# Layer norm, V and Q projection of the next tile moved into the tail of the attention tile before

## The edit

The layer norm of tile ti+1 and the transposes of its result are emitted between the second and the third group of heads of tile ti, in place of after its output projection. The V and Q projections move into a new function, `emit_vq`, that is emitted for tile ti+1 after the mixing of tile ti and before its transposes and output projection. V is now accumulated in `psA[:, 1024:2048]`, which the scores use until the last exponential, in place of psB; it waits for the transposed input and for the last exponential. Q waits for the mixing and, in its third and fourth chunk, for the evictions of V. The K projection waits for the evictions of Q, of the output projection of the tile before and for the gates of the tile before.

```diff
--- before.py
+++ after.py
@@ -292,6 +292,9 @@
         te_after_tile = {}
         te_projq_d = {}
         kg_evac_d = {}
+        exp_last_sc_d = {}
+        qv_evac_d = {}
+        sc_gate_d = {}
         ve_after_xuse = {}
         ve_after_x2 = {}
         ln1_done_d = {}
@@ -358,6 +361,73 @@
                      V(o_xn1 + tc * 1024, 1024)) for tc in range(QC)])
             xf_done_d[tj] = dtr[pj].n
 
+        def emit_vq(tj):
+            pj = tj % 2
+            slotj = (tj % NT) % 2
+            te_vq = {}
+            vev = {}
+
+            @block.tensor
+            def _(t, pj=pj, tj=tj):
+                t.wait_ge(dtr[pj].h, xf_done_d[tj])
+                if tj == 0:
+                    t.wait_ge(ve.h, init_ve)
+                else:
+                    t.wait_ge(sc.h, exp_last_sc_d[tj - 1])
+                ve0v = ve.n
+                for tc in range(QC):
+                    for og in range(2):
+                        if tc == 1:
+                            t.wait_ge(ve.h, ve0v + og + 1)
+                        reg = psA[:, 1024 + og * 512:1024 + (og + 1) * 512]
+                        for c in range(NCH):
+                            mm = t.matmul(reg,
+                                          V(o_XF + c * TILE + tc * 128, 128),
+                                          wv_(o_wv + c * 1024 + og * 512, 512),
+                                          start=(c == 0), stop=(c == NCH - 1))
+                        te_vq[("v", tc, og)] = I(te, mm)
+
+            @block.vector
+            def _(v, slotj=slotj):
+                for tc in range(QC):
+                    for og in range(2):
+                        v.wait_ge(te.h, te_vq[("v", tc, og)])
+                        vev[(tc, og)] = I(ve, v.tensor_copy(
+                            V(o_VR + (slotj * 2 + tc) * 1024 + og * 512, 512),
+                            psA[:, 1024 + og * 512:1024 + (og + 1) * 512]))
+
+            @block.tensor
+            def _(t, tj=tj):
+                if tj >= 1:
+                    t.wait_ge(ve.h, mix_done_d[tj - 1])
+                ve0q = ve.n
+                for oc in range(NCH):
+                    reg = psA[:, (oc % 4) * 512:(oc % 4) * 512 + 256]
+                    if oc >= 4:
+                        t.wait_ge(ve.h, ve0q + oc - 3)
+                    elif oc == 2:
+                        t.wait_ge(ve.h, vev[(1, 0)])
+                    elif oc == 3:
+                        t.wait_ge(ve.h, vev[(1, 1)])
+                    for c in range(NCH):
+                        mm = t.matmul(reg, wv_(o_wq + c * 1024 + oc * 128, 128),
+                                      V(o_XF + c * TILE, TILE),
+                                      start=(c == 0), stop=(c == NCH - 1))
+                    te_vq[("q", oc)] = I(te, mm)
+
+            @block.vector
+            def _(v):
+                for oc in range(NCH):
+                    v.wait_ge(te.h, te_vq[("q", oc)])
+                    reg = psA[:, (oc % 4) * 512:(oc % 4) * 512 + 256]
+                    v.tensor_copy(ar_t.ap()[0:64, o_QF + (2 * oc) * TILE:o_QF + (2 * oc + 1) * TILE],
+                                  reg[0:64, :])
+                    v.drain()
+                    v.tensor_copy(ar_t.ap()[0:64, o_QF + (2 * oc + 1) * TILE:o_QF + (2 * oc + 2) * TILE],
+                                  reg[64:128, :])
+                    I(ve, v.drain())
+            qv_evac_d[tj] = ve.n
+
         emit_ln1_xf(0)
 
         for ti in range(min(B * NT, DBG_A_TILES)):
@@ -383,61 +453,16 @@
                         x_in[b2, T2 * TILE:(T2 + 1) * TILE, :].rearrange(
                             "(tc p) f -> p tc f", p=128)), 16)
 
-
+            if ti == 0:
+                emit_vq(0)
             te_v = {}
 
             @block.tensor
-            def _(t, par=par, ti=ti):
-                t.wait_ge(dtr[par].h, xf_done_d[ti])
-                if ti == 0:
-                    t.wait_ge(ve.h, init_ve)
-                else:
+            def _(t, ti=ti):
+                t.wait_ge(ve.h, qv_evac_d[ti])
+                if ti >= 1:
                     t.wait_ge(ve.h, aof_done_d[ti - 1])
-                    t.wait_ge(ve.h, mix_done_d[ti - 1])
-                for tc in range(QC):
-                    if tc == 1:
-                        t.wait_ge(ve.h, ve.n + 2)
-                    for og in range(2):
-                        reg = psB[:, og * 512:(og + 1) * 512]
-                        for c in range(NCH):
-                            mm = t.matmul(reg,
-                                          V(o_XF + c * TILE + tc * 128, 128),
-                                          wv_(o_wv + c * 1024 + og * 512, 512),
-                                          start=(c == 0), stop=(c == NCH - 1))
-                        te_v[("v", tc, og)] = I(te, mm)
-                ve0q = ve.n + 2 * QC
-                for oc in range(NCH):
-                    reg = psA[:, (oc % 4) * 512:(oc % 4) * 512 + 256]
-                    if oc >= 4:
-                        t.wait_ge(ve.h, ve0q + oc - 3)
-                    for c in range(NCH):
-                        mm = t.matmul(reg, wv_(o_wq + c * 1024 + oc * 128, 128),
-                                      V(o_XF + c * TILE, TILE),
-                                      start=(c == 0), stop=(c == NCH - 1))
-                    te_v[("q", oc)] = I(te, mm)
-
-            @block.vector
-            def _(v, slot=slot):
-                for tc in range(QC):
-                    for og in range(2):
-                        v.wait_ge(te.h, te_v[("v", tc, og)])
-                        I(ve, v.tensor_copy(
-                            V(o_VR + (slot * 2 + tc) * 1024 + og * 512, 512),
-                            psB[:, og * 512:(og + 1) * 512]))
-                for oc in range(NCH):
-                    v.wait_ge(te.h, te_v[("q", oc)])
-                    reg = psA[:, (oc % 4) * 512:(oc % 4) * 512 + 256]
-                    v.tensor_copy(ar_t.ap()[0:64, o_QF + (2 * oc) * TILE:o_QF + (2 * oc + 1) * TILE],
-                                  reg[0:64, :])
-                    v.drain()
-                    v.tensor_copy(ar_t.ap()[0:64, o_QF + (2 * oc + 1) * TILE:o_QF + (2 * oc + 2) * TILE],
-                                  reg[64:128, :])
-                    I(ve, v.drain())
-            qv_evac = ve.n
-
-            @block.tensor
-            def _(t):
-                t.wait_ge(ve.h, qv_evac)
+                    t.wait_ge(sc.h, sc_gate_d[ti - 1])
                 ve0k = ve.n
                 for oc in range(NCH):
                     reg = psA[:, (oc % 4) * 512:(oc % 4) * 512 + 256]
@@ -513,6 +538,7 @@
                     dst = glgrT.ap()[:, qc * 32:(qc + 1) * 32].rearrange(
                         "p (g h) -> p h g", g=2)
                     sc_gate[qc] = I(sc, s.activation(dst, reg, AF.Sigmoid))
+            sc_gate_d[ti] = sc_gate[QC - 1]
 
             @block.tensor
             def _(t, T=T):
@@ -717,6 +743,8 @@
             mix_marks = {}
             kc_all = [2, 3] if n == 0 else [0, 1, 2, 3]
             for hf in range(4):
+                if hf == 2 and ti + 1 < B * NT:
+                    emit_ln1_xf(ti + 1)
                 te_sb = {}
                 sc_exp = {}
                 sregs = [psA[:, 1024:1536], psA[:, 1536:2048]]
@@ -805,6 +833,7 @@
                         I(te, mmA)
                         mix_marks[(hf, qc)] = I(te, mmB)
 
+            exp_last_sc_d[ti] = sc.n
 
             @block.vector
             def _(v, par=par):
@@ -831,6 +860,9 @@
                     I(ve, v.drain())
             mix_done = ve.n
             mix_done_d[ti] = mix_done
+
+            if ti + 1 < B * NT:
+                emit_vq(ti + 1)
 
             @block.sync
             def _(sy, par=par):
@@ -869,9 +901,6 @@
                     I(ve, v.drain())
             aof_done = ve.n
             aof_done_d[ti] = aof_done
-
-            if ti + 1 < B * NT:
-                emit_ln1_xf(ti + 1)
 
             @block.sync
             def _(sy, par=par):
```

## The program it belongs to

```python
x = x + attn(layernorm(x))
x = x + ffn(layernorm(x))

# attn
Q, K, V = x @ wq, x @ wk, x @ wv                    # 16 heads of 64
local = softmax(mask(Q K^T / 8)) V                  # causal window of 256
GQ, GK, GV = x @ wgq, pool(x @ wgk), pool(x @ wgv)  # 8 heads, 64 pooled positions
rem = softmax(mask(GQ GK^T / 8)) GV @ r_out_w
out = (sigmoid(Q.gate_local) * local + sigmoid(Q.gate_remote) * rem) @ w_out

# ffn: three times
h = h + qlora(gelu(layernorm(qlora(h))))            # 4-bit weights, dequantised, rank-32 correction
```

## Baseline

| | |
|---|---|
| time, median of 2 runs | 4541.31 us (4534.12 to 4548.51) |
| time of the profiled execution | 4496.31 us |
| its span, slowest core | 4494.8 us (cores: 4485.3 to 4494.8) |
| granted TensorE clock, all cores | 0.729 to 0.731 |
| TensorE matmul busy | 2569.4 us (57%) |
| VectorE busy | 1982.5 us (44%) |
| ScalarE busy | 1009.7 us (22%) |
| share of the chain that ended last: PE, DVE, issue, ACT, DMA | 42%, 26%, 9%, 9%, 6% |

### Profiler output for the unedited kernel

One profiled execution on the slowest core, in us unless ns is written; L12 is line 12 of the kernel. 1 busy time (PEld: TensorE's weight loads), 2 busy tenths in 40 slices (PEclk: granted clock), 3 DMA queues, 4 the chain that ended last, 5 costly groups with the idle time before them and its releaser, 6 DMA issues.

```text
span 4494.8 us, 57450 instructions; the slowest of 8 cores (4485.3 to 4494.8 us)
## 1 busy us (share of the span) xinstructions
PE 2569.4 (57%) x20176; PEld 1621.5 (36%) x20176; DVE 1982.5 (44%) x3863; ACT 1009.7 (22%) x1729; POOL 76.9 (2%) x126
## 2 busy tenths in 40 slices
PE   0555555554655546555554465666757574756566
PEld 0333333332433333333331143433434343434343
DVE  1444344443444434443442345454545454554444
ACT  0221222123211232113224522111211121112111
POOL 1000000000000000000001100000000000000000
PEclk9766666665666656666675588887888797978788
DMA  8011101111111101111032301010010101010100
GB/s 126 13 31 24 31 13 27 27 29 22 18 31 25 30 13 26 27 29 31 13 33 68 86 1 48 1 32 16 19 29 6 43 1 47 1 47 1 47 1 29
DMA packets 259705, 128.18 MB, mean 29 GB/s; under 512 B 229232, under 2 KB 233504, under 8 KB 259424
## 3 DMA queue, kind: packets, MB, share of 16 engines
q1 hardware_dynamic: 228864, 79.72, 8.4%
q0 software_dynamic: 30560, 44.79, 5.4%
HBM read 61.99 MB, written 25.17 MB: 19 GB/s over the span
## 4 chain that ended last, share of the span: by engine, by line
PE 42%; DVE 26%; issue 9%; ACT 9%; DMA 6%; DVEq 2%; another core or an unknown queue 2%; SPq 2%; ACTq 1%; POOL 0%; POOLq 0%
PE psA L1220 6%; DMA arena<-arena 5%; PE psB L1388 4%; PE psA L1388 4%; PE psB L854 3%; PE psB L403 3%; PE psA L739 3%; ACT arena L761 3%; PE psA L447 2%; DVE arena L1331 2%; DVE arena L1325 2%; DVE arena L1297 2%; DVE arena L773 2%; DVE arena L1242 2%
## 5 line engine op out<-in xcount | busy, mean ns | idle before, releaser
L1220 PE MATMUL psA<-arena,wbig 128*128 128x256 bf16 x3072 | 451.6, 296 | 23.6 <-DVEq L1245 23.6
L1220 PEld LDWEIGHTS psA<-arena,wbig 128*128 128x128 bf16 x3072 | 290.6, 105 | 133.3 <-issue 54.9
L773 DVE TENSOR_TENSOR arena<-arena,mlocS 128x512 bf16<-128x512 bf16 x480 | 204.0, 425 | 301.0 <-ACT arena L761 279.5
L739 PE MATMUL psA<-arena 64*128 64x256 bf16 x960 | 251.4, 393 | 148.8 <-ACT arena L761 147.5
L403 PE MATMUL psB<-wbig,arena 128*128 128x512 bf16 x512 | 147.0, 452 | 328.3 <-DMA arena<-arena 313.2
L1242 DVE TENSOR_SCALAR arena<-psA,biasS 128x256 bf16<-128x256 f32 x384 | 185.7, 484 | 229.4 <-PE psA L1226 183.0
L1305 ACT ACT_TABLE_LOAD x48 | 61.6, 1283 | 992.7 <-DVEq L1298 992.7
L761 ACT ACTIVATE arena<-psA 128x512 bf16<-128x512 f32 x480 | 261.2, 594 | 59.4 <-PE psA L739 57.3
L854 PE MATMUL psB<-arena,wbig 128*128 128x256 bf16 x1024 | 150.0, 321 | 148.6 <-DMA arena<-arena 148.6
L1388 PE MATMUL psA<-arena,wbig 128*128 128x256 bf16 x1536 | 220.8, 292 | 0.0
L403 PEld LDWEIGHTS psB<-wbig,arena 128*128 128x128 bf16 x512 | 55.2, 112 | 416.4 <-issue 381.5
(11 more groups left out here) (166 smaller groups left out, 4306.3 us busy)
## 6 DMA issues: line engine op xcount, KB each, us to landing
y<-arena SPq DMA_DIRECT2D x16, 1024.0 KB, 4.4
arena<-qT POOLq DMA_DIRECT2D x48, 256.0 KB, 2.6
arena<-x_in POOLq DMA_DIRECT2D x16, 512.0 KB, 7.5
x2scr<-arena SPq DMA_DIRECT2D x16, 512.0 KB, 3.3
arena<-x2scr POOLq DMA_DIRECT2D x16, 512.0 KB, 6.4
arena<-arena SPq DMA_TRANSPOSE x224, 3.2
wbig<-wq POOLq DMA_DIRECT2D x1, 2048.0 KB, 18.3
wbig<-wk POOLq DMA_DIRECT2D x1, 2048.0 KB, 29.8
```

What stands on the lines that cost most here:

```text
L739: mm = t.matmul(reg[:, hh * 256:(hh + 1) * 256], ar_t.ap()[0:64, o_KR + h * 2 * W + sl * W + koff: o_KR + h * 2 * W + sl * W + koff + 128] ...
L773: v.tensor_tensor(dst.rearrange("p (g q) -> p g q", g=2), dst.rearrange("p (g q) -> p g q", g=2), mkv, op=ALU.mult)
L1220: t.matmul(reg, wTv(i0, c, oc * 128, 128), V(hin_o + c * TILE, TILE), start=(c == 0), stop=False)
```

## Expected

Nothing is saturated; a serial chain through all engines bounds the tile. 24 us less 4.5 and 1.5, net 18 to 19.5 per tile over 15 tiles, saves 270 to 290 us: 4262 us, 8 in 10 between 4215 and 4345.

## Timing with the edit

New time over old: 0.929, so faster.

| | before | after |
|---|---|---|
| time, median of all runs | 4535.89 us (10 runs) | 4193.28 us (13 runs) |
| lowest and highest run | 4494.68 and 4580.12 us | 4185.91 and 4281.76 us |
| ratio of undisturbed runs | | 0.929 (95% interval 0.9245 to 0.9335) |
| span of core 5 in the profiled execution | 4494.8 us | 4182.0 us |
| granted TensorE clock, core 5, mean | 0.729 | 0.751 |

A forecast was written before the change was run, and what follows sets the result against it.

The forecast's parts named there:

- The starting number: Time of the kernel before from which the gain was subtracted: 4541 us, median of two timed runs; 270 to 290 us came off.
- The size of the net gain per tile: Whole tile: 24 us gained less 4.5 and 1.5 given back, net 18 to 19.5 us, for 15 tiles with a successor.
- From the start of the mixing to the first K matmul: Tile's end: V runs during mixing, output projection follows at once; K starts about 28 us after mixing began, not 52.
- The give-back behind the first K matmul: K's evictions on VectorE wait for the output's transposes and the residual add (about 6.5 us): 4.5 us given back.
- The layer norm between two groups of heads: Attention: 6.1 us of VectorE in 5.49 us of idle, plus ScalarE's square root and exponential table loads: 1.5 us given back.
- the strongest way to no gain: Lower clock through V, Q, output and K adds about 17 us per tile, layer norm 6; near 4530 us; within 2%: 0.04.

## Looking back

### Why the prediction was right in its mechanism and missed the time

The main cause of the gain is that TensorE no longer stands still at the end of a tile. Before, it waited 9.15 us for the mixing and the transposes of the mixed tile, and 12.78 us for the layer norm and the transposes of the next one. After, V and Q of the next tile run in the first of these waits, and the layer norm with its transposes runs inside the attention. A tile takes 123.5 us in place of 144.1, for 15 tiles 310 us, which is the whole difference of the spans of core 5 (4494.8 and 4182.0 us) but for 3 us. With the layer norm moved alone a tile took 136.5 us, with V and Q moved and the layer norm late 138.5; with both moved, but V held back until after the mixing, 128.5. The parts alone gave 7.4 and 5.4 us, both together 20.6.

**The forecast of 4262 us (4215 to 4345) was 69 us too high; 4193 was measured.** The sign and the place of each term were right. Two steps failed.

**The starting number.** The prediction took its 270 to 290 us off 4541 us, the median of two timed runs (4534 and 4549). The profiled execution, whose rows gave every term, had taken 4496 us, and in 13 later runs of the kernel before the median was 4501 and the lowest 4497. Of the ten runs of the kernel before that stand beside the kernel after, four took 4495 to 4504 us and six 4534 to 4580, the first two among the six: that both lay up there was bad luck, and the profiled execution at 4496 us was the hint. So about 41 of the 69 us lie in the start, and the other 28 in the next step. With the same terms, the subtraction from the profiled execution gives 4206 to 4226 us. Terms read from one execution belong to that execution's time.

**The size of the net gain per tile: 18 to 19.5 us forecast, 20.6 measured**, 15 times. Term by term:

- From the start of the mixing to the first K matmul 28 us were forecast in place of 52; it took 25.5 (1092.29 to 1117.79 in the tile that was read, and as the mean of 15 tiles of core 5, against 51.8 before). This term failed. The forecast let V and Q keep their 19.7 us and added 9.9 for the output projection, called an upper end, and 1.2 for the last eviction. That makes 30.8 and not 28; 28 comes out if the wait of 2.84 us for Q's evictions, which was part of the 19.7, is left out, and the forecast did not say so. In the trace V and Q took 15.9 us (1092.63 to 1108.50): the first half of the output projection ran while VectorE still evicted Q, so that wait was filled with work, and V's second half waited 0.15 us in place of 0.94. The output projection took 7.3 us, all at 2.4 GHz, and 7.9 with a wait of 0.55 in it. So of the 2.5 us that lie between 28 and 25.5, about 2.0 are the output projection, which was counted at the duration that it had at the lower clock.
- The give-back behind the first K matmul was forecast as 4.5 us and measured 4.6 (26.4 in place of 21.8 us to the pooled latents). In the tile that was read K's first eviction starts 6.2 us after the first K matmul in place of 1.2, and then the evictions come without a gap, 8.9 us to the next block in place of 10.0, which makes 3.9; the rest is that the latent queries behind wait longer (2.75 in place of 1.73 us) and run slower (3.38 us for their second half in place of 2.13).
- The layer norm between two groups of heads was forecast as 1.5 us. From the last mask of one group to that of the next 12.0 us pass in place of 11.1 in the tile that was read, and the rest of the tile took 1.1 us longer as the mean. The forecast counted a reload of the exponential's table as new; ScalarE reloaded that table for every group of heads before the change too, and the page has 64 loads at the exponential's line in that kernel.

So 26.3 less 4.6 and 1.1 makes the 20.6 measured, where the forecast had 24 less 4.5 and 1.5.

**The clock.** The prediction named as the strongest way to no gain that TensorE would be kept at the lower clock. It was the other way round, by windows of core 5 after (columns: window, its length, busy us of each engine with counts, granted clock, share of DMA, GB/s):

```profile
1092.60:1101.60 9.00, 8.85 (x39) 3.58 (x36) 6.03 (x9) 0.00 (x0) 0.00 (x0) 0.81 0.31 58
1101.60:1108.50 6.90, 6.90 (x65) 6.17 (x64) 5.24 (x12) 0.00 (x0) 0.00 (x0) 1.00 0.01 2
1108.50:1117.50 9.00, 7.31 (x66) 6.09 (x63) 5.60 (x14) 0.00 (x0) 0.00 (x0) 1.00 0.00 1
```

V still begins at 1.2 GHz, coming out of the attention, where the granted clock is 0.50, and its first half takes 5.28 us where it took 5.30; Q and the output projection run at 2.4. The output projection was at 0.72 in the kernel before, coming out of a pause. The Trainium skill, in "TensorE: Matmul & The Clock Gate" (part 1, the clock gate), says that the default state is throttled and activity releases the throttle; the trace agrees. But the clock is the smaller part: with matmuls that nobody reads put into the two waits of the kernel before, its output projection took 7.15 us in place of 9.2 (means of core 0), a tile 141.6 in place of 143.9, and the kernel 4468 us in place of 4501. That is 2.4 of the 20.6 us; in the kernel after the shorter output projection is part of the first term above and not an addition to it.

### What to carry to other kernels

Where a chain runs through several engines and none is full, look for what the idle engine could do whose input doesn't depend on what it waits for, and move the producer of that input early enough too: here the consumer alone gave 5.4 us per tile, the producer alone 7.4, both 20.6. Put the producer where its engine idles anyway; 6.4 us of layer norm in a gap of 5.5 us cost about 1. When work is moved, ask as well what the engine that comes next was waiting for, since an eviction wait may be filled by the new neighbour; add the forecast's terms up once more before it is used, and take the sum off the time of the execution that the rows come from.

### What the runs showed of the hardware

- TensorE kept the 2.4 GHz over a pause of 2.20 us (the output projection behind the added matmuls, 64 matmuls of 256 columns in 7.15 us), and lost them behind a pause of 4.09 us: V's first half took 5.25 us, as slow as after a pause of 12.78 us (5.30). With the layer norm moved alone, a pause of 4.02 us inside V did the same (5.00 us for 16 matmuls in place of 3.61). In the window of the 4.09 us pause itself the granted clock was still 1.00; it is lower in the one behind. So nearly filling a wait can be worth nothing to the work behind it.
- The length of the pause alone does not decide it. In the kernel after, the second half of K ran at a granted clock of 1.00 behind a pause of 3.63 us, and the second half of the latent queries at 0.55 behind a shorter one of 2.75 us (3.38 us for 16 matmuls, the 16 ahead of the pause took 1.91). And K came out of a pause of 2.84 us at 0.81 in the kernel before (8.81 us for 64 matmuls), but out of one of 2.87 us at 1.00 with the layer norm moved alone (7.15 us).
- ScalarE's change from square root to exponential cost one load of 1.28 us and no more (timeline of ScalarE, core 5, after):

```profile
1069.46 1.28 ACT L335 ACT_TABLE_LOAD   x1 [6.54 <-DVEq L327]
...
1071.61 0.20 ACT L335 ACTIVATE sigv<-stat 128x1 f32<-128x1 f32 x1 [0.66 <-DVEq L327]
1071.83 1.28 ACT L789 ACT_TABLE_LOAD   x1
1073.13 1.08 ACT L789 ACTIVATE arena<-psA 128x512 bf16<-128x512 f32 x2
```

The load starts 0.02 us after the square root has ended and the exponential 0.02 us after the load. The Trainium skill, in "ScalarE: Activation LUTs" (What ACT_TABLE_LOAD costs), gives about 1.28 us for the load, which the trace confirms, and about 1.38 us for a drain on top, for which there is no room in these rows.
